# Two more rounds summed by GpSimd and shorter planned times in a pairwise-interaction kernel

## The edit

Rounds 23 and 26 of the last block, which are narrow, go to GpSimd's tree; `z_pool` gets a third tile for the narrow filling, and two matmuls with the identity add it into `z_ps` behind the last narrow round. The selector matmuls of the two rounds go away. The planned times UNIT and ROUND go from 0.95 to 0.915 and from 1.0 to 0.96, so that the plan may order transposes, sums and units differently.

```diff
-POOL_ROUNDS = [3, 8, 11, 15]
+POOL_ROUNDS = [3, 8, 11, 15, 23, 26]
...
-        z_pool = sb("z_pool", [PART, SUB, CHUNKS, PART])
+        z_pool = sb("z_pool", [PART, NARROW_Z + 1, CHUNKS, PART])
...
-        FIRST, EVERY, UNIT, PAIR, ROUND = 6.0, 2.5 * CHUNKS, 0.95, 0.2 * CHUNKS, 1.0
+        FIRST, EVERY, UNIT, PAIR, ROUND = 6.0, 2.5 * CHUNKS, 0.915, 0.2 * CHUNKS, 0.96
...
-                k, c = 2 * SUM_ROUNDS.index(s // A_ROUND % ROUNDS), s % A_ROUND
+                k, c = SUM_ROUNDS.index(s // A_ROUND % ROUNDS), s % A_ROUND
...
-                rows = z_pool[:, :, c, :].rearrange("p j (i r w) -> p r j i w", r=2, w=ROWS)
+                if k < WIDE:
+                    rows = z_pool[:, 0:SUB, c, :].rearrange("p j (i r w) -> p r j i w", r=2, w=ROWS)
+                else:
+                    k -= WIDE
+                    rows = z_pool[:, NARROW_Z, c, :].rearrange("p (i r j w) -> p r j i w", r=2, j=SUB, w=2 * NARROW)
                 for r in range(2):
-                    nc.gpsimd.tensor_tensor(rows[:, r, :, :, k:k + 2], sums[:, r, :, :, :, 0], sums[:, r, :, :, :, 1],
+                    nc.gpsimd.tensor_tensor(rows[:, r, :, :, 2 * k:2 * k + 2], sums[:, r, :, :, :, 0], sums[:, r, :, :, :, 1],
...
-                        pe.wait_ge(s_tree, len(POOL_SUPERS) * TREE)
+                        pe.wait_ge(s_tree, len([s for s in POOL_SUPERS if s < A_ROUND * g]) * TREE)
...
+                    if k == NARROW - 1 and g // ROUNDS == BLOCKS - 1:
+                        pe.wait_ge(s_tree, len(POOL_SUPERS) * TREE)
+                        for c in range(CHUNKS):
+                            last = nc.tensor.matmul(z_ps[:, c * PART:c * PART + PART], z_pool[:, NARROW_Z, c, :],
+                                                    ident[:, :], start=False, stop=True, skip_group_check=True)
```

More of the change, by code:

```diff
@@ L693, in sum_round @@
                                                     prod[:, slot, at:at + W],
-                                                    start=(k == 0 and j == 0), stop=(k == NARROW - 1 and j == SUB - 1))
+                                                    start=(k == 0 and j == 0), stop=(k == NARROW - 1 and j == SUB - 1),
+                                                    skip_group_check=True)
+                    if k == NARROW - 1 and g // ROUNDS == BLOCKS - 1:
[3 more added lines that the diff above has]
+                                                    ident[:, :], start=False, stop=True, skip_group_check=True)
                 last.then_inc(s_sum, 1)
```

## The computation

```python
e = jnp.stack([tbl_0[ids[:, 0]], ..., tbl_31[ids[:, 31]]], axis=1)      # (1024, 32, 64)
II, JJ = np.triu_indices(32, k=1)
z = jnp.sum(e, axis=-1)
outer = jnp.einsum('bpd,pde,bpe->bp', e[:, II, :], kernels, e[:, JJ, :])
h = jnp.concatenate([z, outer, dense_ctx], axis=1)
h = jnp.maximum(h @ W_top1 + b_top1, 0.0)
h = jnp.maximum(h @ W_top2 + b_top2, 0.0)
y = h @ W_top3
```

## Where the time went without the edit

| | before |
|---|---|
| time, median of 3 runs | 446.45 us (445.41 to 446.93) |
| profiled execution: time / span | 446.6 us / 444.8 us |
| TensorE (PE) busy | 412.1 us, 93% |
| VectorE (DVE) busy | 327.5 us, 74% |
| ScalarE (ACT) busy | 328.4 us, 74% |
| GpSimd (POOL) busy | 269.9 us, 61% |
| tree additions on GpSimd (L441 and L451) | 24.3 + 2.9 us for 8 units |
| a VectorE multiply of a unit | 1215 ns |
| 345 to 390 us (45 us): PE / DVE busy | 45.0 / 39.45 us |

### One profiled run, no edit

The page is one execution under the profiler, slowest core; times in us unless marked ns, Lnnn a source line. Parts: engine busy times, 40 slices in busy tenths (PEclk is TensorE's granted clock), DMA queues, the critical chain, the costliest instruction groups (busy, mean ns, idle before and its releaser), DMA issues.

```text
span 444.8 us, 9939 instructions
## 1 busy us (share of the span) xinstructions
PE 412.1 (93%) x3024; PEld 227.5 (51%) x3024; DVE 327.5 (74%) x317; ACT 328.4 (74%) x2596; POOL 269.9 (61%) x318
## 2 busy tenths in 40 slices
PE   0277989999999999999999999995999999999997
PEld 0144555566655555666555556563444456644432
DVE  1047888998988999988889898984889998831011
ACT  2219699987499999993999999939769995740101
POOL 6777777777777777777777777777788600000000
PEclk9999999999999999999999999997999999999999
DMA  4544455111111111111111111116100000000000
GB/s 135 154 122 122 127 155 143 31 28 29 28 28 26 29 29 27 30 28 29 28 28 27 26 28 29 29 28 194 28 4 2 0 2 1 2 1 1 0 0 0
DMA packets 11784, 19.53 MB, mean 44 GB/s; under 512 B 5042, under 2 KB 5170, under 8 KB 11603
## 3 DMA queue, kind: packets, MB, share of 16 engines
q0 software_dynamic: 8192, 8.40, 10.3%
q1 hardware_dynamic: 3250, 10.36, 7.1%
q10 hardware_dynamic: 288, 0.13, 0.2%
HBM read 18.88 MB, written 0.00 MB: 42 GB/s over the span
## 4 chain that ended last, share of the span: by engine, by line
PE 62%; POOL 24%; issue 9%; DMA 2%; DVE 2%; POOLq 0%; DVEq 0%
POOL x_nat L429 24%; PE t_ps L656 23%; PE t_ps L644 11%; PE z_ps L675 9%; PE t_ps L751 4%; PE z_ps L692 3%; PE t_ps L770 3%; PE xt_ps L623 3%; DMA x_nat<-in_tbl,ids_all 2%; PE xt_ps L751 2%; DVE prod L604 1%; PE t_ps L658 1%; PE t_ps L779 1%; PE z_ps L751 1%; DVE x L551 1%
## 5 line engine op out<-in xcount | busy, mean ns | idle before, releaser
L429 POOL DMA_INDIRECT x_nat<-in_tbl,ids_all x256 | 242.0, 945 | 79.0 <-issue 76.2
L516 ACT ACTIVATE prod_nat<-prod_nat 128x64 f32<-128x64 f32 x1024 | 244.7, 242 | 12.1 <-DVE prod_nat L588 11.9
L604 DVE TENSOR_TENSOR prod<-t_ps,x 128x1024 f32<-128x1024 f32 x168 | 196.1, 1215 | 14.0 <-PE t_ps L658 14.0
L516 ACT ACTIVATION_READ_ACCUMULATOR prod_nat<-prod_nat 128x1 f32 x1024 | 192.6, 188 | 0.0
L656 PE MATMUL t_ps<-x,k_sb 64*128 64x256 f32 x736 | 185.3, 394 | 4.6 <-DVE x L551 4.4
L658 PE MATMUL t_ps<-x,k_sb 64*128 64x256 f32 x672 | 169.8, 392 | 0.0
L656 PEld LDWEIGHTS t_ps<-x,k_sb 64*128 64x128 f32 x736 | 133.2, 190 | 53.9 <-DVE prod L604 23.7
L658 PEld LDWEIGHTS t_ps<-x,k_sb 64*128 64x128 f32 x672 | 121.1, 189 | 0.0
L588 DVE TENSOR_TENSOR prod_nat<-t_ps,x_nat 128x1024 f32<-128x1024 f32 x64 | 76.4, 1216 | 11.2 <-PE t_ps L644 11.2
L480 ACT ACTIVATE x_junk<-x_nat 128x64 f32<-128x64 f32 x256 | 61.5, 243 | 26.7 <-DMA x_nat<-in_tbl,ids_all 26.4
L644 PE MATMUL t_ps<-k_sb,x 64*128 64x512 f32 x288 | 75.6, 624 | 0.6 <-DVE x L551 0.6
(11 more groups left out here) (53 smaller groups left out, 177.8 us busy)
## 6 DMA issues: line engine op xcount, KB each, us to landing
k_sb<-in_kmat SPq DMA_DIRECT2D x16, 512.0 KB, 3.5
x_nat<-in_tbl,ids_all POOLq DMA_INDIRECT x256, 2.5
x_nat<-in_w SPq DMA_DIRECT2D x1, 1024.0 KB, 5.1
x_nat<-in_w SPq DMA_DIRECT2D x1, 512.0 KB, 7.3
x_nat<-in_w SPq DMA_DIRECT2D x2, 128.0 KB, 6.1
z_sb<-in_dense_t SPq DMA_DIRECT2D x2, 64.0 KB
ids_all<-in_ids ACTq DMA_DIRECT2D x1, 96.0 KB, 3.6
ids_all<-in_ids ACTq DMA_DIRECT2D x1, 32.0 KB, 1.9
```

The source lines that it names most:

```text
L429: nc.gpsimd.indirect_dma_start(x_nat[:, b % X_BLOCKS, c, D * f:D * f + D], None, tables[f], bass.IndirectOffsetOnAxis(ap=ids_all[:, at:at ...
L516: last = nc.scalar.activation(part, part, COPY, accum_out=z_nat[:, b % 2, c, row:row + 1])
L604: last = nc.vector.tensor_tensor(dst[:, :, at:at + n, :], src[:, :, at:at + n, :], xj, ALU.mult)
```

## On the chip

Change in run time: -1.1%.

The changed kernel takes 441.19 us (median of 6 runs, 440.86 to 442.73) against 446.38 us before (median of 6 runs; 446.45 us was that of the first three): a ratio of 0.9889, 95% interval 0.9869 to 0.9909. The gain of 5.2 us is clear of the noise and a quarter smaller than the 7.0 us forecast. The profiled execution is the longest of the six, 442.73 us with a span of 440.7 us: it alone shows a mean granted clock of TensorE of 0.996, the other five, 440.86 to 441.41 us, show 1.00.

What follows compares the result with a forecast made beforehand. Behind the early gathers TensorE was taken to set the pace, VectorE close behind. The late break's 6.6 us and the rounds' 0.9 made 7.5, less 0.5 for friction: 7.0 us, so 439.4 us, between 436.0 and 445.0.

Steps and rivals of the forecast that it cites:

- The late break and its slow clock: At 303 us TensorE waits 4.5 us for a gather, then half-speed matmuls lose 2.1 us; both go, giving 6.6 us.
- The place of the postponed transpose: Shorter planned times put the transpose waiting at 303 us about 9 us of work later, near 312 us, behind its landing.
- The weights' load as what made the gather late: At 303 us the awaited gather takes 6.41 us, on DMA engines 80% busy.
- The two rounds: Last block: 1.86 us of summing leaves TensorE, two transposing matmuls come; 1.3 us net, counted as 0.9 us.
- new friction in the order: Allowance for new waits anywhere in the changed order: 0.5 us taken off the gain.
- the start-up: Counter-case: start-up order loses 2 to 3 us more than the late break returns, about 449 us; slower had chance 0.07.

## Looking back

### Why the prediction was right, and too large by a third

The main cause of the gain is the later place of a few transposes near 303 us. Before, TensorE's order held the transpose of a pair 4.5 us ahead of the landing of its gather. The shorter planned times moved it behind the landing, and the stage from the end of block 3 to block 4's wide sums fell from 65.43 to 58.34 us. With that reordering alone, and neither the new times nor the two rounds, the kernel took 440.1 us against 446.9 us, a ratio of 0.9845.

Point by point:

- The late break and its slow clock, forecast at 6.6 us (4.5 of waiting and 2.1 of matmuls at half speed): right. The stage gave 7.1 us, the reordering alone 6.8 us. The rows give nearly all of the 7.1: 4.54 us of waiting; the transpose right behind it, 0.69 us where two records take 0.37; 0.94 us in the next unit; 1.17 us in the twelve matmul records behind that, which took 3.75 us and later 2.58. The half speed is seen in the unit: at a mean granted clock of 0.50 its `t_ps` rows came 0.42 us apart, at 1.00 they come 0.21 us apart. The twelve records ran at a mean of 0.70. The levels are 1.2 and 2.4 GHz. The Trainium skill, in "TensorE: Matmul & The Clock Gate", Part 1: The HAM clock gate, says that the clock gate grants the lower of these two rates after idle stretches and the higher after busy ones, and takes no value between; the distances of 0.42 and 0.21 us agree, and a mean of 0.70 is then a mixture of the two.
- The place of the postponed transpose, forecast near 312 us from a planner clock that runs 3.7% slower over some 240 us, 9 us of work later: it came at 312.58 us, but that agreement is luck. Transposes go only into the slots behind batches of sums, and the plan moved this one by a single slot, four units. The new break before it added the rest: with the break in the middle gone the transpose came at 309.16 us. The real shift was about 6 us and not 9, and the landing, at 308.04 us in the trace before, was passed by about 1 us and not by 4, if the gather landed at the same time there. The step held, with less room than forecast.
- The weights' load as what made the gather late: half right. The gather took 6.41 us during the load and 2.46 us without it. The Trainium skill, in "DMA: Bandwidth & Descriptors", Issuing engines are not separate DMA queues, says that transfers of all issuing engines share the same DMA engines and interleave; the two landing times agree. But with the load alone moved 16 units later the kernel took 446.7 us against 446.9 us: the next transposes waited 3.81 us instead. TensorE's order was ahead of the gathers at more than one place; moving the load did not mend that, and moving the transposes did. The prediction had priced the order, so its sum did not suffer.
- The two rounds, forecast at 0.9 us: over-sized by about half. The last stage gave 0.4 us in the profile. With the rounds alone the kernel took 446.0 us against 446.9 us, a ratio of 0.9991 (0.9978 to 1.0004), and beside the late reordering they gave 0.1 us by the median times; by spans of executions with the same mean granted clock they gave 0.4 and 0.6 us. Of the 1.86 us of selector matmuls, 0.64 us came back as the two identity matmuls between the layers, where TensorE is nearly alone. The other 1.2 us came off in a stretch where VectorE's multiplies stayed as many and follow each other every 1.13 us, busy for 9.24 of the 10 us from 370 on; that they are why it paid little is argued from these rows, not tested.
- "0.5 us for new friction in the order": this is the term that was mis-sized most. The shorter times also moved transposes in the middle. Pair 24, transposed behind unit 71 before, now came behind unit 80, right before the unit that needed it, and TensorE waited 1.96 us for VectorE's copy behind two multiplies; in the profiled execution the clock fell to 0.68 of full in the 5 us behind it, and executions with such a lower mean clock took about 1.3 us more. With pairs 15 and 24, and the steps that the planner ties to them, back at their old places and everything else of the change kept, the kernel took 439.4 us, a ratio of 0.9848 instead of 0.9889 and 0.9885 in the two sets of runs of the changed kernel: 0.4% of 446 us, 1.6 to 1.8 us. Each was measured in a set of its own, against the kernel before beside it; the interval of the first, up to 0.9865, does not reach those of the others, from 0.9868 and 0.9869.

The sum with no friction at all was 7.5 us, and the kernel without the middle break gained 6.6 us (446.0 less 439.4). So of the 1.8 us by which 7.0 was too large, about 1.2 are the friction and about 0.4 the rounds; the rest is within noise.

That pair 15 has to move with pair 24 is a chain in the planner: pair 15, the last of block 1, came at unit 47 instead of 41, so block 1's embedding sums took the slot at unit 57, and the transposes behind it were one slot late when the ScalarE sums took the slot at unit 77. The prediction looked only at the late wait and at the start-up; it did not ask which unit each moved pair is needed by. I also first blamed the wrong pair: with pair 42 moved alone the 1.96 us stayed where they were.

What stays open: whether VectorE's pace is why the two rounds gave only about half a microsecond, how much room the postponed transpose really has, and what each of the transposes that went back with pair 24 is worth by itself.

### What to carry to other kernels

In a fixed order, a load may be consumed too early (the engine waits for the landing) or too late (the engine waits for the copy it just asked for). A change of a planner's constants moves many of these steps at once, and by whole slots, so list every moved step with the time of its landing and the unit that needs it, and look for both. When one wait looks like contention, move the contending transfer alone: if the wait reappears at the next step, the order is ahead of its supply and the contention only chose the place.

Map a time in the trace to a step of the program by rows that are at one place in the program, such as the copies that close a block, before a culprit is named. A forecast time that is met may still hide two errors: compare it again in a kernel where the other effect is gone.

### What the runs showed of the hardware

The same kernel ran with a slow clock in some executions and without it in others: the changed kernel took 440.9 to 441.7 us in the eight executions with a mean granted clock of 1.00 and 442.5 and 442.7 us in the two with 0.996. Both of the latter were profiled, and in both the wait of 1.96 us is followed by a granted clock of about 0.7 over 5 us; no trace was kept of the eight, so that they had the same wait is inferred from the same program. A wait of 2 us thus cost its own length and, by chance, about 1.3 us more. Without the wait the profiled execution showed 1.00 from 110 to 160 us.

The break of 4.5 us was dearer by chance too: in 19 executions of the kernel before, on one chip, none showed 1.00; the eight at 0.996 had a median span of 444.15 us and the eleven at 0.992 one of 445.1 us.

GpSimd's gathers kept their pace of one issue in 1.25 us, and the one that the chain of waits names landed in 2.46 us at a DMA share of 0.15 and in 6.41 us during the load of the weights, at shares of 0.80 and 0.62 in the two windows that it spans.
